# A two-layer scan and mixture-of-experts kernel: routing, scan preparation and shared expert of each layer interleaved into one stage

## The diff under test

Both layers get one stage (`phase0_*`, `phase1_*`) in steps of the gate and up blocks of the shared expert, unrolled where a loop stood before: 24 steps in layer 0 and 12 in layer 1. Each step makes one gate and up block on TensorE, one tanh on ScalarE and the two multiplications of the silu on VectorE. Behind them every engine does a piece of the router, and of the scan's rows (`side_*`, 16 pieces) in layer 0 or the time-step path (`dt_*`) in layer 1. The down products of a token block come one step after the last gate and up block of it. They have two PSUM banks in turn where they had four. The router keeps bank 6 for all its products, and the side pieces share bank 7. In layer 0 the logarithm of the softplus is taken once per half over all tokens behind the last piece, with the two VectorE operations that need it behind the last addition of the shared expert. The shared weights are loaded ahead of the store of the normalized rows, and the first half of the experts' gate and up weights ahead of the router's end. In layer 1 the hidden blocks lie in the memory of the normalized rows, so VectorE waits ahead of the first silu until those are stored, `weights1_vector` moves behind the stage, and a semaphore marks the end of the scan's constants.

The pieces of the router on VectorE (`route_*_vector`) are the lines of `route_vector` above, cut at its waits, with bank 6 in place of banks 4 to 7; their bodies are left out, and so are removed ones that stand in the kernel above.

```diff
@@ shared by both layers @@
+SH_BANKS = (2, 2)
...
+    def side_bank(pe, free, n):
+        if n:
+            pe.wait_ge(free, n)
+        return bank[:, 7, :]
+    def route_logits_tensor(pe, l, wr, nr):
+        s = ly[l]
+        pe.wait_ge(s.tr_free, KD * TT // 4)
+        pe.wait_ge(s.w_router, 16 * (2 - l))
+        for t in range(TT):
+            for k in range(KD):
+                last = nc.tensor.matmul(bank[:, 6, t * nr:(t + 1) * nr], xnT[:, k, t * P:(t + 1) * P], wr[:, k, :],
+                                        start=(k == 0), stop=(k == KD - 1))
+        last.then_inc(s.logits, 1)
+    def route_ranks_tensor(pe, l, m):
+        s = ly[l]
+        pe.wait_ge(s.logits, 2)
+        pe.wait_ge(s.mask_ready, l + 1)
+        nc.tensor.matmul(bank[:, 6, 0:TT * E], before[:, :], m["mask"], start=True, stop=True).then_inc(s.ranks, 1)
+        nc.tensor.matmul(bank[:, 6, TT * E:2 * TT * E], ones[:, :], m["mask"], start=True, stop=True).then_inc(s.ranks, 1)
+    def route_tokens_tensor(pe, l, K, m):
+        s = ly[l]
+        NT = (NT0, NT1)[l] + AHEAD
+        pe.wait_ge(s.onehots, l + 1)
+        for n in range(TT * K):
+            last = nc.tensor.matmul(bank[:, 6, 0:NT], m["row_1h"][:, n, :], m["tile_1h"][:, n, :],
+                                    start=(n == 0), stop=(n == TT * K - 1))
+        last.then_inc(s.tokens, 1)
...
+    def route_scores_vector(v, l, nr, m):
...
+    def route_top_vector(v, l, m):
...
+    def route_pick_vector(v, l, K, m):
...
+    def route_mask_vector(v, l, K, m):
...
+    def route_count_vector(v, l, m):
...
+    def route_tiles_vector(v, l, m):
...
+    def route_slots_vector(v, l, K, m):
...
+    def route_rows_vector(v, l, K, m, n0, n1):
+        v.wait_ge(vec.sem, vec.now)
+        n = n1 - n0
+        vec.done(nc.vector.tensor_tensor(m["row_1h"][:, n0:n1, :], m["row_f"][:, n0:n1].unsqueeze(2).to_broadcast([P, n, P]),
+                                         iota[:, None, :].to_broadcast([P, n, P]), ALU.is_equal))
+    def route_tile_rows_vector(v, l, K, m, n0, n1):
...
+    def route_token_rows_vector(v, l, K, m, t0, t1):
...
+    def route_index_vector(v, l, m):
...
+    def shared_up_tensor(pe, l, F, sg, su, n):
+        s = ly[l]
+        c, f = divmod(n, F)
+        pe.wait_ge(s.sh_free, n + 1)
+        g = 2 * (n % 2)
+        for w, b in ((sg, g), (su, g + 1)):
+            for k in range(KD):
+                last = nc.tensor.matmul(bank[:, b, :], w[:, k, f * P:(f + 1) * P], xnT[:, k, c * 512:(c + 1) * 512],
+                                        start=(k == 0), stop=(k == KD - 1))
+        last.then_inc(s.sh_in, 1)
+    def shared_down_tensor(pe, l, F, sd, shT, c, j):
+        s = ly[l]
+        if j == 0:
+            pe.wait_ge(s.sh_free, c * F + F + 2)
+        n = c * 4 + j
+        pe.wait_ge(s.sh_pfree, n + 1)
+        for f in range(F):
+            last = nc.tensor.matmul(bank[:, 4 + n % 2, 0:D], shT[:, (c * F + f) % shT.shape[1], j * P:(j + 1) * P], sd[:, f, :],
+                                    start=(f == 0), stop=(f == F - 1))
+        last.then_inc(s.sh_out, 1)
+    def shared_tanh(act, l, th, n):
+        s = ly[l]
+        act.wait_ge(s.sh_in, n + 1)
+        act.wait_ge(s.sh_free, n + 1)
+        nc.scalar.activation(th[:, n % 2, :], bank[:, 2 * (n % 2), :], ACT.Tanh, scale=0.5).then_inc(s.sh_tanh, 1)
+    def shared_silu(v, l, th, shT, n):
+        s = ly[l]
+        g = 2 * (n % 2)
+        v.wait_ge(s.sh_tanh, n + 1)
+        vec.done(nc.vector.scalar_tensor_tensor(th[:, n % 2, :], th[:, n % 2, :], 1.0, bank[:, g, :], ALU.add, ALU.mult))
+        v.wait_ge(vec.sem, vec.now)
+        nc.vector.scalar_tensor_tensor(shT[:, n % shT.shape[1], :], th[:, n % 2, :], 0.5, bank[:, g + 1, :],
+                                       ALU.mult, ALU.mult).then_inc(s.sh_free, 1)
+    def shared_add(v, l, scale, c, j):
+        s = ly[l]
+        t = c * 4 + j
+        v.wait_ge(s.sh_out, t + 1)
+        xt = x0[:, t, :]
+        if scale is None:
+            nc.vector.tensor_tensor(xt, bank[:, 4 + t % 2, 0:D], xt, ALU.add).then_inc(s.sh_pfree, 1)
+        else:
+            nc.vector.scalar_tensor_tensor(xt, bank[:, 4 + t % 2, 0:D], scale[:, t:t + 1], xt, ALU.mult, ALU.add).then_inc(s.sh_pfree, 1)
...
@@ layer 0 @@
-        shT0 = y[:, :, :].rearrange("p h t -> p (h t)")[:, 0:F0 * 512].rearrange("p (f t) -> p f t", f=F0)
-        drT = areaA[0:R0, TT * D + m0["words"]:TT * D + m0["words"] + T]
+        shT0 = y[:, :, :].rearrange("p h t -> p (h t)").rearrange("p (f t) -> p f t", t=512)
+        drT = dx[0:R0, 1, :]
         odd_sum = areaA[:, 0:TT * D].rearrange("p (t d) -> p t d", d=D)
...
-        def scan_rows_tensor(pe):
-            pe.wait_ge(w_scan, 16 * 7)
-            pe.wait_ge(s.tr_free, KD * TT // 4)
-            with pe.Fori(0, NB) as c:
...
+        SIDE_UP = {0: 0, 1: 1, 2: 2, 3: 3, 4: 4, 5: 5, 14: 6, 15: 7, 16: 8, 17: 9, 18: 10, 20: 14, 21: 15}
+        SIDE_DOWN = {(2, 0): 11, (2, 1): 12, (2, 2): 13}
+        UPS = NB * F0
+        RANKS_UP, TOKENS_UP = 5, 14
+        def downs_at(n):
+            return (n - F0 - 1) // F0 if n > F0 and (n - 1) % F0 == 0 else None
+        def side_tensor(pe, n):
+            o = side_bank(pe, side_free, n)
+            if n < NB:
                 for k in range(KD):
...
+                    last = nc.tensor.matmul(o[0:R0, :], wdr[:, k, :], xnT[:, k, n * 512:(n + 1) * 512], start=(k == 0), stop=(k == KD - 1))
+                last.then_inc(row_full, 1)
+            elif n < 2 * NB:
+                c = n - NB
                 for k in range(KD):
...
+                    last = nc.tensor.matmul(o[0:96, :], wbc[:, k, :, :].rearrange("p r n -> p (r n)"), xnT[:, k, c * 512:(c + 1) * 512],
                                             start=(k == 0), stop=(k == KD - 1))
                 last.then_inc(row_full, 1)
-            with pe.Fori(0, NB) as c:
...
-        def scan_rows_scalar(act):
+            else:
+                c, hf = divmod(n - 2 * NB, 2)
+                nc.tensor.matmul(o, wdt[:, hf * P:(hf + 1) * P], drT[:, c * 512:(c + 1) * 512], start=True, stop=True).then_inc(z_full, 1)
+        def side_scalar(act, n):
+            if n < NB:
+                act.wait_ge(row_full, n + 1)
+                nc.scalar.activation(drT[:, n * 512:(n + 1) * 512], bank[0:R0, 7, :], ACT.Copy).then_inc(side_free, 1)
+            elif n >= 2 * NB:
+                c, hf = divmod(n - 2 * NB, 2)
+                at = slice(c * 512, (c + 1) * 512)
+                act.wait_ge(z_full, n - 2 * NB + 1)
+                sca.done(nc.scalar.activation(delta[:, hf, at], bank[:, 7, :], ACT.Abs, bias=b_dt[:, hf:hf + 1]))
+                act.wait_ge(sca.sem, sca.now)
+                nc.scalar.activation(dx[:, hf, at], delta[:, hf, at], ACT.Exp, scale=-1.0).then_inc(z_exp, 1)
+        def side_vector(v, n):
+            if NB <= n < 2 * NB:
+                at = slice((n - NB) * 512, (n - NB + 1) * 512)
+                v.wait_ge(row_full, n + 1)
+                v.wait_ge(vec.sem, vec.now)
+                vec.done(nc.vector.tensor_copy(parts[:, at], bank[0:96, 7, :]))
+                v.wait_ge(vec.sem, vec.now)
+                nc.vector.tensor_tensor(temp[0:96, :], bank[0:96, 7, :], parts[:, at], ALU.subtract).then_inc(side_free, 1)
+                v.wait_ge(side_free, n + 1)
+                vec.done(nc.vector.tensor_copy(parts[32:64, at], temp[32:64, :]))
+                vec.done(nc.vector.tensor_copy(mid[64:96, :], temp[64:96, :]))
+                v.wait_ge(vec.sem, vec.now)
+                vec.done(nc.vector.tensor_tensor(temp[64:96, :], temp[64:96, :], mid[64:96, :], ALU.subtract))
+                v.wait_ge(vec.sem, vec.now)
+                vec.done(nc.vector.tensor_copy(parts[64:96, at], temp[64:96, :]))
+            elif n >= 2 * NB:
+                c, hf = divmod(n - 2 * NB, 2)
+                at = slice(c * 512, (c + 1) * 512)
+                v.wait_ge(z_exp, n - 2 * NB + 1)
+                v.wait_ge(z_free, n - 2 * NB) if n > 2 * NB else v.wait_ge(vec.sem, vec.now)
+                nc.vector.tensor_scalar(delta[:, hf, at], bank[:, 7, :], b_dt[:, hf:hf + 1], 0.0, ALU.add, ALU.max).then_inc(side_free, 1)
+                vec.done(nc.vector.tensor_scalar(temp, dx[:, hf, at], 1.0, None, ALU.add))
+                v.wait_ge(vec.sem, vec.now)
+                vec.done(nc.vector.scalar_tensor_tensor(temp, temp, 1.0, dx[:, hf, at], ALU.subtract, ALU.subtract))
+                v.wait_ge(vec.sem, vec.now)
+                v.wait_ge(side_free, n + 1)
+                nc.vector.tensor_tensor(delta[:, hf, at], delta[:, hf, at], temp, ALU.subtract).then_inc(z_free, 1)
+        def phase0_tensor(pe):
+            route_logits_tensor(pe, 0, wr0, E + 1)
+            pe.wait_ge(w_scan, 16 * 7)
+            pe.wait_ge(s.w_shared, 64)
+            pe.wait_ge(s.pads, 1)
+            for n in range(UPS):
+                shared_up_tensor(pe, 0, F0, sg0, su0, n)
+                if n in SIDE_UP:
```

(309 more changed lines are left out.)

215 lines of the change are left out of this document (112 added, 103 removed).

## The program it belongs to

```python
# per layer: x = x + scan(layernorm(x)) + ffn(layernorm(x));  T = 2048 tokens, D = 256
# layer 0 scan: x_dbl = x @ W_xproj.T;  delta_raw, Bm, Cm = split(x_dbl, [64, 80])
delta = softplus(delta_raw @ W_dt.T + b_dt)          # then the selective scan over 512 steps
# layer 0 ffn: 16 experts of width 176, top 4, and a shared expert of width 704
topk_w, topk_idx = top_k(softmax(x @ gate_w.T), 4);  topk_w /= topk_w.sum()
shared = _silu_mul(x @ shared_gate_up.T, SI) @ shared_down.T
shared = shared * sigmoid(x @ shared_gate_vec.T)
out = shared + sum over experts e of (silu_mul(x @ w_gu[e].T) @ w_d[e].T) * combine[:, e]
# layer 1 scan (64 heads, state 128): proj = x @ in_proj_w.T; dt is its last 64 columns
dt = softplus(dt + dt_bias);  A = -exp(A_log)
y = _ssd(x * dt[..., None], dt * A, Bm, Cm)          # needs the running sums of dt * A
# layer 1 ffn: 16 experts of width 176, top 2 of sigmoid scores, shared expert of width 352
y0 = (silu(x @ sw1.T) * (x @ sw3.T)) @ sw2.T
```

## The kernel as it stood

| | us |
|---|---|
| median of 3 runs | 1398.27 |
| lowest and highest | 1396.02 and 1398.31 |
| the profiled execution's own time | 1388.11 |
| its span | 1386.4 |
| TensorE matmuls busy (PE) | 1066.6 (77%) |
| VectorE busy (DVE) | 904.3 (65%) |
| ScalarE busy (ACT) | 512.8 (37%) |
| GpSimd busy (POOL) | 438.8 (32%) |
| mean granted TensorE clock, of full speed | 0.891 |

### Profiler output for the unedited kernel

How to read it: one execution, slowest core, us unless ns; L and a number is a source line. 1 busy time by engine, 2 the same in 40 slices (tenths; PEclk the granted TensorE clock), 3 DMA queues, 4 the chain that set the end, 5 groups by cost and what they waited for, 6 DMA issues and landing times.

```text
span 1386.4 us, 19696 instructions
## 1 busy us (share of the span) xinstructions
PE 1066.6 (77%) x6464; PEld 637.4 (46%) x6464; DVE 904.3 (65%) x1489; ACT 512.8 (37%) x1131; POOL 438.8 (32%) x334
## 2 busy tenths in 40 slices
PE   2560799978788877775561886999889978898796
PEld 2140455554444444443441454556546544465354
DVE  3679322258988899899527744566566655565685
ACT  2460111135544555454021014444454454344432
POOL 1000100037788777876010600332233322222000
PEclk9855899999989899997665999999999999899998
DMA  9006720038888887888760012453354434443012
GB/s 372 7 0 199 219 52 0 0 99 147 153 145 152 150 154 133 145 143 144 198 141 15 16 23 61 96 122 86 87 110 106 97 71 96 98 86 73 12 56 68
DMA packets 116992, 143.22 MB, mean 103 GB/s; under 512 B 35830, under 2 KB 103142, under 8 KB 116710
## 3 DMA queue, kind: packets, MB, share of 16 engines
q0 software_dynamic: 34464, 77.92, 30.5%
q1 hardware_dynamic: 82438, 64.14, 16.6%
HBM read 72.80 MB, written 39.46 MB: 81 GB/s over the span
## 4 chain that ended last, share of the span: by engine, by line
PE 33%; DVE 9%; DMA 6%; ACT 3%; issue 3%; SPq 2%; POOL 1%; ACTq 0%; DVEq 0%; POOLq 0%
PE bank L1075 3%; PE bank L1082 3%; PE bank L1453 3%; PE bank L1412 3%; DMA sum<-yo,to_i 3%; PE bank L415 2%; PE bank L1389 2%; PE bank L1402 2%; DVE cv L1628 2%; PE bank L1404 2%; PE bank L424 2%; PE bank L1439 2%; PE bank L1470 1%; DMA crow<-cp_d 1%; PE bank L1069 1%
## 5 line engine op out<-in xcount | busy, mean ns | idle before, releaser
L1148 POOL DMA_INDIRECT sum<-yo,to_i x48 | 76.5, 1593 | 381.2 <-ACT yo L1102 367.0
L828 POOL DMA_INDIRECT xg<-xn_d,token_i x80 | 90.0, 1125 | 311.9 <-ACT xgT L725 151.9
L821 POOL DMA_INDIRECT sum<-yo,to_i x80 | 150.9, 1886 | 53.9 <-issue 49.8
L668 PE MATMUL bank<-areaA,xgT 128*128 x320 | 127.8, 526 | 16.3 <-ACT xgT L725 8.0
L685 PE MATMUL bank<-areaA,hidT 88*128 x320 | 93.3, 415 | 42.1 <-ACT hidT L735 31.7
L1578 DVE TENSOR_TENSOR areaD<-areaD,gb 128x512 f32<-128x512 f32 x128 | 87.7, 690 | 34.9 <-ACT areaD L1539 23.1
L801 DVE TENSOR_TENSOR_SCAN xnT<-areaB,xnT 128x1024 f32<-128x1024 f32 x44 | 100.8, 2292 | 3.9 <-DVE xnT L797 0.5
L1539 ACT ACTIVATE areaD<-bank 128x512 f32<-128x512 f32 x128 | 76.1, 595 | 65.5 <-PE bank L1404 60.5
L685 PEld LDWEIGHTS bank<-areaA,hidT 88*128 88x128 f32 x320 | 56.7, 197 | 76.1 <-issue 71.3
L668 PEld LDWEIGHTS bank<-areaA,xgT 128*128 128x128 f32 x320 | 59.9, 205 | 62.1 <-issue 46.5
L415 PE MATMUL bank<-xnT,areaB 128*128 x192 | 84.8, 602 | 1.9 <-issue 1.9
(11 more groups left out here) (330 smaller groups left out, 2314.7 us busy)
## 6 DMA issues: line engine op xcount, KB each, us to landing
y<-xnT POOLq DMA_DIRECT2D x22, 1024.0 KB
wst<-gu_f SPq DMA_DIRECT2D x96, 176.0 KB
y<-areaB POOLq DMA_DIRECT2D x10, 1024.0 KB
wst<-down_f SPq DMA_DIRECT2D x48, 176.0 KB
gu_f<-in_gu POOLq DMA_DIRECT2D x1, 5632.0 KB, 18.3
areaA<-in_gu SPq DMA_DIRECT2D x2, 2816.0 KB
sum<-yo SPq DMA_DIRECT2D x2, 2176.0 KB, 15.0
down_f<-in_down POOLq DMA_DIRECT2D x1, 2816.0 KB, 24.1
```

The lines of the kernel that those rows point to most:

```text
L668: last = nc.tensor.matmul(bank[:, GB + q % 2, 0:2 * FI], xgT[:, q % 2, k, :], wgu0_of(e, k), start=(k == 0), stop=(k == KD - 1))
L821: nc.gpsimd.indirect_dma_start(sum0_d[q % 2], bass.IndirectOffsetOnAxis(ap=to_i[:, q:q + 1], axis=0), yo[:, q % 5, :], None, compute_op=AL ...
L828: nc.gpsimd.indirect_dma_start(xg[:, q % 5, :], None, xn_d[0], bass.IndirectOffsetOnAxis(ap=token_i[:, q:q + 1], axis=0)).then_inc(s.gathe ...
```

## Timing with the edit

Run time went down by 4.9%.

| | before | after |
|---|---|---|
| median, us | 1398.29 (4 runs) | 1328.94 (4 runs, 1325.08 to 1336.83) |
| ratio of the times | | 0.9513, 95% interval 0.9461 to 0.9564 |
| span of the profiled execution, us | 1386.4 | 1330.7 |

The account below looks back on a forecast made before the run. Preparation was taken as bound by VectorE's chains, the shared expert by TensorE. Overlaid, layer 0 takes 196 us instead of 253 and layer 1 120 instead of 140: 1398 - 57 - 20 = 1321 us, range 1298 to 1352 us.

Parts of the forecast that it names:

- 160 us of TensorE at full clock: Layer 0's merged stage: TensorE's shared expert, 130.2 us, plus its preparation work scaled to full clock, 30 us.
- 20 us of steps set by VectorE: Layer 0's merged stage: an estimated 20 us for steps in which VectorE takes longer than TensorE.
- 5 us for the load of the shared weights: Layer 0's merged stage: an estimated 5 us for loading the shared expert's weights.
- 11 us of tail: Layer 0, behind the last addition: VectorE still has eight halves' worth of additions and multiplications, 5.5 + 5.5 us.
- this stage and its tail at 120 us instead of 140: Layer 1's merged stage with what follows it: 120 us where 140 us stood, 20 us less.
- Its TensorE work was taken as 82 us: Layer 1's merged stage: TensorE's 69.4 us plus 21.8 us scaled by a clock of 0.56, 82 us.
- what the sum had left over, 38 us: Layer 1's merged stage: the part of the forecast 120 us not covered by TensorE's 82 us.
- The prediction allowed 20 us for it, half of them hidden: Layer 1's first silu waits for the normalized rows' store: 20 us, half hidden under router logits and first blocks.
- The way to the other side: Both merged stages: queued pieces make TensorE wait inside every step, its clock falls, about 1425 us; chance of slower 0.03.
- The price put on this way, 1425 us: Whole kernel if TensorE's clock falls: layer 0's 160 us become about 275, layer 1's stage about 145.

## Looking back

### Why the time fell, and where the prediction was sized wrongly

**The main cause: TensorE's idle time in layer 0.** Before, VectorE's chains of routing and scan preparation ran for 113 us with TensorE idle for 65 of them, and then the shared expert ran for 140 us with TensorE busy 130 us. Laid over each other they take 196 us where they took 253. TensorE's idle time fell from 74.4 to 22.8 us, and its busy time from 178.6 to 173.2 us, 57 us in all. The whole change kept a ratio of 0.9513 to the time before. With the stage merged in layer 0 alone the kernel kept 0.9591. With the same pieces put back in sequence in layer 0, and layer 1 still merged, it had 0.9973 and took 1388.85 us. So the order of the pieces is what pays.

**Less work is not the cause.** The change also takes the logarithm once per half, drops ScalarE's table loads between functions, removes loops and loads weights earlier. With all of that kept and the pieces in sequence, ScalarE was busy 13.4 us in the preparation instead of 40.0 and VectorE 73.9 instead of 83.9, and the preparation took 119 us instead of 113. VectorE's work there was only moved behind the shared expert (123.8 us over both stages, 124.8 before), and its waits in the preparation grew from 29.1 to 45.1 us: for ScalarE's results in the softplus pieces 13.1 us where it was 5.7, and for the router's logits 9.8 us where it was 3.3. The pieces share one PSUM bank there, where the kernel before spread them over four. That this bank costs what the lighter work saves was only argued; no run tried the pieces with more banks.

**Layer 0: the sum was right by luck, as two terms in it were not.** The prediction had 160 us of TensorE at full clock plus 36 us beside it: 20 us of steps set by VectorE, 5 us for the load of the shared weights and 11 us of tail, 196 us. Measured were 173.2 us busy at a granted clock of 0.92, and 22.8 us idle. TensorE did not get the full clock of 2.4 GHz all through the merged stage (173.2 us at 0.92 is 159 us at full clock), and it waited less than allowed for: some 14 us in the steps and none for the load inside the stage. The two errors of 13 us cancel. The tail that was forecast at 11 us shows as 10 us with TensorE nearly idle:

```profile
220.00:230.00 10.00, 1.35 (x7) 0.56 (x6) 9.76 (x7) 0.00 (x0) 0.00 (x0) 0.80 0.59 210
```

**Layer 1: half of what was forecast.** The prediction put this stage and its tail at 120 us instead of 140, for 20 us. It went from 143.5 to 133.6 us, and the times with and without it differ by 11 us. The step that failed is the size of the stage. Its TensorE work was taken as 82 us, the shared expert's part as it had run before at a clock of 0.93 and only the preparation's scaled to full clock. It measured 96.4 us at a clock of 0.81, hardly more than the 0.79 of before. The idle time, 37 us, was what the sum had left over, 38 us; it was 50 us before.

Of these 37 us, 13.8 are two waits of TensorE for VectorE's additions, which free the two banks of the down products. In the longer one, 8.2 us, VectorE was at pieces of the router and of the time-step path, and at a silu, that are queued ahead of the addition. The prediction did not name this wait, and no run moved those pieces or gave the down products more banks. Two more waits are the price of how the overlap was bought, and each was tried. The hidden blocks lie where the normalized rows were, so the first silu waited 25.9 us for the store of those rows, which stood in SyncE's queue behind a wait and a row of small loads. The prediction allowed 20 us for it, half of them hidden. With the store ahead of the small loads the silu still waited 20.3 us for its tanh, and the stage took 127.9 us, so the store had cost 5.7 us. And the indices came at 761 us, as late as before, though the stage had begun 58 us earlier: cut in pieces between the blocks, the router took 113 us from the stage's start where it had taken 55. So GpSimd's constants behind the indices ended after the stage, and TensorE stood for 10.0 us. With the constants ahead of the indices the stage took 124.2 us.

The two stages account for the whole: 57.6 and 9.9 us in the traces, where 57 and 20 us were forecast, and the medians are 69 us apart.

**The scans did not pay for it.** In the profiled execution layer 1's scan took 549.4 us after and 537.4 us before. With layer 0 in sequence and the same layer 1 code it took 539.5 us, with both layers merged and only the store ahead 539.6 us, and with layer 1's stage of before 540.2 us. Over the six profiled executions the 4304 matmuls of that stretch are busy between 468.4 us at a clock of 0.97 and 484.7 us at 0.93, and the busy time multiplied by the clock is 451 to 454 us in each. The 12 us belong to the clock granted in that execution and not to the change. The spread of the changed kernel's four runs stays open: they took 1332.4, 1325.1, 1325.5 and 1336.8 us at mean clocks of 0.898, 0.904, 0.896 and 0.901, which do not follow the times.

**The way to the other side did not come about.** It had TensorE waiting inside each step until its clock falls to its lower level of 1.2 GHz, with matmuls of 1061 ns instead of 592. In layer 0 the pieces of one step are short enough against the blocks: the clock was 0.92, the gate and up matmuls took 608 ns on average where they took 602, and TensorE waited for little but the down products' two banks (11.2 us in two waits). In layer 1 TensorE did wait inside the stage, 13.8 us for those banks, but the clock of 0.81 was not below the 0.79 of before. The price put on this way, 1425 us, was also too low for its own mechanism: 160 us of matmuls slowed from 592 to 1061 ns are 287 us and not 275, and the 36 us beside them, and in layer 1 the 38 us, were left out. With them it comes to about 1510 us.

### What to carry to other kernels

Where a stage bound by VectorE's dependent chains stands ahead of one bound by TensorE, cut the first in pieces and queue them between the blocks of the second. Forecast the gain as TensorE's idle time that disappears, and take TensorE's work at the clock of a comparable busy stretch, not at full clock. Then look at what the overlap has tightened: memory that is reused sooner waits for its store, work that used to hide behind a slow stage (constants, weight scaling) comes to its end, a chain cut in pieces ends later than it did in one go, and a PSUM bank stays taken while pieces are queued ahead of the operation that frees it.

### What the runs showed of the hardware

GpSimd's memsets held up VectorE's operations from SBUF to SBUF, however small. In the kernel before, the scaling of 128x2 elements took 5.39 us while two memsets ran, and ended when the second did:

```profile
761.46 5.39 DVE L1550 TENSOR_SCALAR a<-a 128x2 f32<-128x2 f32 x1
761.56 3.51 POOL L1154 MEMSET crow<- 64x4096 bf16 x1
765.02 1.80 POOL L1155 MEMSET minus_pick<- 96x2048 bf16 x1
```

The scaling of `w_out` shows the same. It took 1390 ns in the kernel after, beside GpSimd's constants, and 350 ns in the kernel that makes these constants ahead of the indices (count, busy us and mean ns):

```profile
L1961 DVE TENSOR_SCALAR w_out<-w_out,norm_w 128x256 f32<-128x256 f32 x4 | 5.3, 1390 | 0.0
```

```profile
L1961 DVE TENSOR_SCALAR w_out<-w_out,norm_w 128x256 f32<-128x256 f32 x4 | 1.1, 350 | 0.0
```

The Trainium skill, page "SBUF — State Buffer", section "SBUF: two separate sides", says that VectorE and GpSimd share one pair of ports as an exclusive lock: a GpSimd operation, or a VectorE operation in a mode that uses two ports, gets it for the whole instruction, and the other is blocked fully. The trace agrees: 5.39 us for an operation of a size that takes 0.17 us undisturbed (`conv_b`, 128x6, with the constants ahead of the indices). That these scalings ran in such a mode was not shown. In layer 1's stage of the kernel after this made up only 4 us of VectorE's time, behind the last silu.
